# Attention scores: from one 128-row matmul to two accumulating 64-row matmuls on both row tiles

### What is the reference?

```python
scores = jnp.einsum('bhsd,bhtd->bhst', q, k) * SCALE      # 16 heads, head width 16, S = 4096
attn = jax.nn.softmax(scores, axis=-1)
out = jnp.einsum('bhst,bhtd->bhsd', attn, v)
```

### What does the change do?

The operands of the scores are laid out anew. `q_high` and `k_high` hold the four largest products' parts, `q_rest` and `k_rest` the two smallest ones and the maximum's rows; each of them once on partitions 0 to 63 and once on 64 to 127. The two copies of the queries hold different quarters of the tokens. A score of 512 queries is now two matmuls into the same bank, a `rest` one of 35 rows that starts it and a `high` one of 64 rows that ends it, both on the row tile where these queries lie; scores 0 and 2 are on one row tile, 1 and 3 on the other. The maxima are no longer issued in pairs: each waits for one free bank. Two of the four stand between the parts of scores 0 and 1, on the other row tile, and the last two follow all scores, directly ahead of the values. The row of negated maxima is copied by six transfers a round and not three, and the zero rows are gone.

```diff
-                    def max_pair(slot0, k, b, m, half):
-                        queries = slice(half * HALF + (m // NCH) * P, half * HALF + (m // NCH + 1) * P)
-                        c = (m % NCH) // HALVES * CH
-                        pe.wait_ge(sem("slot_used"), slot0 + k + 2)
-                        nc.tensor.matmul(ps[:, MB + k % MRING, :], q_low[:, b, queries], k_low[:, b, c:c + CH],
-                                         start=True, stop=True).then_inc(sem("slot_done"), 1)
-                        nc.tensor.matmul(ps[:, MB + (k + 1) % MRING, :], q_all[HIGH_ROW:P, b, queries], k_all[HIGH_ROW:P, b, HALF + c:HALF + c + CH],
+                    def maximum(slot0, k, b, m, half):
+                        x, block = 1 - m % 2, half * BLOCK + m // 2 // NCH * P
+                        rows = slice(x * ROW_TILE, (x + 1) * ROW_TILE)
+                        c = m // 2 % NCH * CH
+                        pe.wait_ge(sem("slot_used"), slot0 + k + 1)
+                        nc.tensor.matmul(ps[:, MB + k % MRING, :], q_high[rows, b, block:block + P], k_high[rows, b, c:c + CH],
                                          start=True, stop=True).then_inc(sem("slot_done"), 1)
...
+                        def operands(kt, j):
+                            x, column = j % 2, half * BLOCK + j // 2 * CH
+                            return x * ROW_TILE, slice(kt * P, (kt + 1) * P), slice(column, column + CH)
+
+                        def score_rest(kt, j):
+                            r, keys, queries = operands(kt, j)
+                            pe.wait_ge(sem("exp_done"), 4 * (it * KT + kt) + j + 1)
+                            nc.tensor.matmul(ps[:, SC + j, :], k_rest[r:r + LOW_ROWS, b, keys], q_rest[r:r + LOW_ROWS, b, queries],
+                                             start=True, stop=False)
+
+                        def score_high(kt, j):
+                            r, keys, queries = operands(kt, j)
+                            nc.tensor.matmul(ps[:, SC + j, :], k_high[r:r + ROW_TILE, b, keys], q_high[r:r + ROW_TILE, b, queries],
+                                             start=False, stop=True).then_inc(sem("score_done"), 1)
 
                         for kt in range(KT):
-                            maxima(4 * kt)
-                            for j in range(4):
-                                pe.wait_ge(sem("exp_done"), 4 * (it * KT + kt) + j + 1)
-                                nc.tensor.matmul(ps[:, SC + j, :], k_all[:, b, kt * P:(kt + 1) * P],
-                                                 q_all[:, b, half * HALF + j * CH:half * HALF + (j + 1) * CH],
-                                                 start=True, stop=True).then_inc(sem("score_done"), 1)
-                            maxima(4 * kt + 2)
+                            score_rest(kt, 0)
+                            next_maximum(4 * kt)
+                            score_high(kt, 0)
+                            score_rest(kt, 1)
+                            next_maximum(4 * kt + 1)
+                            score_high(kt, 1)
+                            score_rest(kt, 2)
+                            score_rest(kt, 3)
+                            score_high(kt, 2)
+                            score_high(kt, 3)
+                            next_maximum(4 * kt + 2)
+                            next_maximum(4 * kt + 3)
...
                             if kt:
                                 weigh_values(it, kt - 1)
```

More of the change, by code:

```diff
@@ L38 @@
 SHIFT_ROW = 32
-HIGH_ROW = 64
+LOW_ROWS = SHIFT_ROW + SPLITS
+ROW_TILE = 64
+BLOCK = T // 2 // HALVES
 HALF = T // 2
@@ L1413, in attend @@
         SLOTN = SLOT0 + SLOTS * (ROUNDS - 1) + 2
-        QM, QS = 10 * 16, 4 * 16
+        QM, QS, QR = 10 * 16, 8 * 16, 6 * 16
         with ExitStack() as s9:
[L1416 to L1419, removed]
+            q_high = sb("q_high", [P, 2, HALF], bf16, stack=s9)
+            q_rest = sb("q_rest", [P, 2, HALF], bf16, stack=s9)
+            k_high = sb("k_high", [P, 2, T], bf16, stack=s9)
+            k_rest = sb("k_rest", [P, 2, T], bf16, stack=s9)
             vst = sb("vst", [P, KT, 32], stack=s9)
@@ L1443, in head_rows @@
                         return parts[which, first:first + n, ds(h * HD, HD), tokens]
[L1445 to L1454, removed]
@@ L1456, in load_rest, with load_high @@
-                    def load_rest(h, b):
-                        for r, (q, k) in enumerate(LOW_PAIRS):
-                            sp.dma_start(q_all[r * HD:(r + 1) * HD, b, :], head_rows(0, q, 1, h, everything)).then_inc(sem("rest_loaded"), 16)
-                            sp.dma_start(k_all[r * HD:(r + 1) * HD, b, :], head_rows(1, k, 1, h, everything)).then_inc(sem("rest_loaded"), 16)
+                    everything = slice(0, T)
+                    def load_high(h, b):
+                        for x in range(2):
+                            q, k = q_high[x * ROW_TILE:(x + 1) * ROW_TILE, b, :], k_high[x * ROW_TILE:(x + 1) * ROW_TILE, b, :]
+                            mine = slice(x * HALF, (x + 1) * HALF)
+                            sp.dma_start(q[0:32, :], head_rows(0, 0, 2, h, mine)).then_inc(sem("high_loaded"), 16)
+                            sp.dma_start(q[32:48, :], head_rows(0, 1, 1, h, mine)).then_inc(sem("high_loaded"), 16)
+                            sp.dma_start(q[48:64, :], head_rows(0, 0, 1, h, mine)).then_inc(sem("high_loaded"), 16)
+                            sp.dma_start(k[0:32, :], head_rows(1, 0, 2, h, everything)).then_inc(sem("high_loaded"), 16)
+                            sp.dma_start(k[32:64, :], head_rows(1, 0, 2, h, everything)).then_inc(sem("high_loaded"), 16)
@@ new lines, in load_rest @@
+                    def load_rest(h, b):
+                        for x in range(2):
+                            mine = slice(x * HALF, (x + 1) * HALF)
+                            for r, (q, k) in enumerate(LOW_PAIRS):
+                                at = slice(x * ROW_TILE + r * HD, x * ROW_TILE + (r + 1) * HD)
+                                sp.dma_start(q_rest[at, b, :], head_rows(0, q, 1, h, mine)).then_inc(sem("rest_loaded"), 16)
+                                sp.dma_start(k_rest[at, b, :], head_rows(1, k, 1, h, everything)).then_inc(sem("rest_loaded"), 16)
@@ L1461, in shift_rows @@
                     def shift_rows(event, b, half):
                         sp.wait_ge(sem("rows_ready"), event + 1)
[L1463 to L1466, removed]
+                        for x in range(2):
+                            for r in range(SPLITS):
+                                n = BLOCK // P
+                                at = x * ROW_TILE + SHIFT_ROW + r
+                                sp.dma_start(q_rest[at:at + 1, b, half * BLOCK:(half + 1) * BLOCK].rearrange("r (t q) -> r t q", q=P),
+                                             msb[(2 * r + x) * n:(2 * r + x + 1) * n, :]).then_inc(sem("rows_loaded"), 16)
@@ L1470, in head @@
                             sp.wait_ge(sem("score_done"), 8 * KT * h + 1)
-                            sp.wait_ge(sem("max_loaded"), QM * (h + 1))
-                            load_max(h + 1, 1 - b)
+                            sp.wait_ge(sem("high_loaded"), QM * (h + 1))
+                            load_high(h + 1, 1 - b)
                             sp.wait_ge(sem("rest_loaded"), QS * (h + 1))
@@ L1477, in head @@
                             shift_rows(2 * h + 2, 1 - b, 0)
-                    load_max(0, 0)
-                    sp.wait_ge(sem("operands_cleared"), 4)
+                    load_high(0, 0)
                     load_rest(0, 0)
@@ L1487, in _ @@
                     head(H - 1, 1, last=True)
-                    sp.wait_ge(sem("rows_loaded"), 16 * SPLITS * ROUNDS)
+                    sp.wait_ge(sem("rows_loaded"), QR * ROUNDS)
                 @block.scalar
@@ L1511, in _ @@
                 def _(pool):
[L1512 to L1517, removed]
+                    c = Steps(pool, sem("ones_set"))
+                    for x in range(2):
+                        at = x * ROW_TILE + SHIFT_ROW
+                        c.add(nc.gpsimd.memset(k_rest[at:at + SPLITS, :, :], 1.0))
+                        c.wait()
                     s = Steps(pool, sem("v_init"))
@@ L1574, in sum_values @@
                         i.then_inc(sem("av_done"), 1)
-                    pe.wait_ge(sem("max_loaded"), QM)
-                    for m in range(0, MAXES, 2):
-                        max_pair(0, m, 0, m, 0)
+                    pe.wait_ge(sem("high_loaded"), QM)
+                    for m in range(MAXES):
+                        maximum(0, m, 0, m, 0)
                     turn_maxima(0, MAXES, 1)
-                    for m in range(0, AHEAD, 2):
-                        max_pair(0, MAXES + 2 + m, 0, m, 1)
-                    pe.wait_ge(sem("operands_cleared"), 4)
+                    for m in range(AHEAD):
+                        maximum(0, MAXES + 2 + m, 0, m, 1)
+                    pe.wait_ge(sem("ones_set"), 2)
```

(36 more changed lines are left out.)

### What did one profiled run look like?

The page is one execution under the profiler, slowest core; times in us unless marked ns, Lnnn a source line. Parts: engine busy times, 40 slices in busy tenths (PEclk is TensorE's granted clock), DMA queues, the critical chain, the costliest instruction groups (busy, mean ns, idle before and its releaser), DMA issues. The chain is left out here.

```text
span 4542.2 us, 76038 instructions
## 1 busy us (share of the span) xinstructions
PE 4038.0 (89%) x22076; PEld 1537.5 (34%) x22076; DVE 3514.6 (77%) x6036; ACT 2504.7 (55%) x4675; POOL 283.8 (6%) x210
## 2 busy tenths in 40 slices
PE   8973998787359999999999999999999999997878
PEld 5642665454112222222222222222222222223546
DVE  3258444168699999999999999999999999974416
ACT  1142222013217777777777777777777777784302
POOL 0014110013500000000000000000000000001001
PEclk9996998788659999999999999999999999999879
DMA  2000002802200000000000000000000000000371
GB/s 89 0 0 0 0 0 111 334 1 94 85 15 8 22 9 15 22 2 23 22 1 23 22 2 23 18 6 23 10 14 22 3 21 22 1 2 3 127 315 37
DMA packets 66485, 175.79 MB, mean 39 GB/s; under 512 B 8440, under 2 KB 33560, under 8 KB 62024
## 3 DMA queue, kind: packets, MB, share of 16 engines
q1 hardware_dynamic: 66120, 171.23, 10.9%
HBM read 154.00 MB, written 16.78 MB: 38 GB/s over the span
## 5 line engine op out<-in xcount | busy, mean ns | idle before, releaser
L1642 DVE TENSOR_REDUCE mp<-ps 128x1 f32<-128x512 f32 x4116 | 2647.6, 686 | 176.5 <-PE ps L1545 94.8
L1505 ACT ACTIVATE pb<-ps 128x512 f32<-128x512 f32 x4096 | 2112.7, 602 | 750.2 <-PE ps L1613 750.0
L1572 PE MATMUL ps<-pb,vst 128*32 128x512 f32 x8200 | 1093.9, 605 | 5.7 <-ACT pb L1505 5.7
L1613 PE MATMUL ps<-q_all,k_all 128*128 128x512 bf16 x4096 | 1065.7, 383 | 0.0
L1543 PE MATMUL ps<-k_low,q_low 64*128 64x512 bf16 x2058 | 813.6, 395 | 181.5 <-DVE mp L1642 102.3
L1545 PE MATMUL ps<-k_all,q_all 64*128 64x512 bf16 x2058 | 813.7, 395 | 0.0
L1543 PEld LDWEIGHTS ps<-k_low,q_low 64*128 64x128 bf16 x2058 | 190.9, 93 | 1486.2 <-DVE mp L1642 1365.8
L1613 PEld LDWEIGHTS ps<-q_all,k_all 128*128 128x128 bf16 x4096 | 317.7, 98 | 499.5 <-ACT pb L1505 221.6
L242 ACT ACTIVATE hT<-ps,b 128x512 f32<-128x512 f32 x128 | 88.0, 687 | 313.5 <-PE ps L266 313.5
L1572 PEld LDWEIGHTS ps<-pb,vst 128*32 128x32 f32 x8200 | 162.2, 108 | 233.0 <-ACT pb L1505 185.7
L266 PE MATMUL ps<-nT,w 128*128 128x512 f32 x512 | 228.4, 605 | 6.2 <-DMA w<-in_W 4.3
(11 more groups left out here) (314 smaller groups left out, 2712.8 us busy)
## 6 DMA issues: line engine op xcount, KB each, us to landing
ring<-in_e_W SPq DMA_DIRECT2D x16, 2048.0 KB, 18.3
ring_again<-in_e_W SPq DMA_DIRECT2D x16, 2048.0 KB, 18.3
ring<-in_e_Wg SPq DMA_DIRECT2D x8, 2048.0 KB, 22.6
ring_again<-in_e_Wg SPq DMA_DIRECT2D x8, 2048.0 KB, 22.5
qk_parts<-part SPq DMA_DIRECT2D x32, 384.0 KB, 2.6
q_all<-qk_parts SPq DMA_DIRECT2D x64, 128.0 KB, 6.2
k_all<-qk_parts SPq DMA_DIRECT2D x32, 256.0 KB
X<-in_x SPq DMA_DIRECT2D x8, 512.0 KB, 8.7
```

The source lines that it names most:

```text
L1505: nc.scalar.activation(pb[:, (4 * kt + j) % PRING, :], ps[:, SC + j, :], ACT.Exp).then_inc(sem("exp_done"), 1)
L1572: i = nc.tensor.matmul(ps[32 * j:32 * j + 32, AV, :], vst[:, kt, :], pb[:, (4 * kt + j) % PRING, :], start=(kt == 0), stop=(kt == KT - 1))
L1613: nc.tensor.matmul(ps[:, SC + j, :], k_all[:, b, kt * P:(kt + 1) * P], q_all[:, b, half * HALF + j * CH:half * HALF + (j + 1) * CH], start ...
L1642: nc.vector.tensor_reduce(mp[:, m // NCH, c:c + 1], ps[:, MB + k % MRING, :], AX.X, ALU.max).then_inc(sem("slot_used"), 1)
```

### How long did it take before?

| what | value |
|---|---|
| device time, median of 3 (lowest to highest) | 4552.13 us (4549.08 to 4556.93) |
| the profiled execution: its own time, its span | 4543.99 us, 4542.2 us |
| busy TensorE matmul / weight load | 4038.0 us (89%) / 1537.5 us (34%) |
| busy VectorE / ScalarE | 3514.6 us (77%) / 2504.7 us (55%) |
| mean granted TensorE clock, of full speed | 0.94 |
| from the start of the first full round's reductions to the next (1701.78 to 1790.61) | 88.83 us |

### Did it help?

New time over old: 0.9827, so faster.

| | before | after |
|---|---|---|
| device time, median (lowest to highest) | 4553.41 us (4549.08 to 4556.93) | 4474.43 us (4472.53 to 4476.62) |
| ratio after / before, 95% interval | | 0.9827 (0.9810 to 0.9844) |
| span of the profiled execution, its mean granted TensorE clock | 4542.2 us, 0.94 | 4474.8 us, 0.93 |
| one tile of keys, from values to values | 2.61 us | 2.50 us |
| the usual round (shortest between two `mq` reductions) | 87.28 us | 84.51 us |

A forecast was written before the change was run, and what follows sets the result against it. The prediction took a loop through the ring of three banks to bind, keeping 2.61 us a tile; 7 us off ahead of round 0, against 10 us for later first maxima and some us in the last round, gave 4552 us, within 4470 and 4640.

The forecast's parts named there:

- no clear side: Whole kernel: chances of 0.36 faster, 0.25 the same, 0.39 slower.
- way to be faster: Values in each tile: their 1.00 us hides waiting; at 0.90 the kernel would take 4455 us. No chance given.
- ways to be slower: Twelve matmuls not overlapping in pairs, or weight loads showing: 0.05 us more a tile, 50 us, 4600 us; no chance given.
- TensorE's saving: Scores and maxima of each tile: row-tiling takes 0.2 us off TensorE.
- six slots of 0.24 us: Row-tiled work of a tile, four scores' parts and four maxima: about 6 x 0.24 us, where 0.32 + 0.97 + 0.32 stood.
- The step that failed: Ring of three banks, old kernel: pair, reduction and freed bank form a binding 1.29 us loop, two turns making 2.61 us.
- The sum that the prediction made: Changed tile: 1.29 us from first to fourth maximum, 0.32 to the values, 1.00 to the next first maximum: 2.61 us.
- the loop through three banks: Changed kernel: the fourth maximum still needs the bank of the same tile's first one, 1.29 us, keeping the old 2.61 us.
- The maxima ahead of the first round: Opening stretch: only these 148 maxima go to 0.61 us each, 148 x 0.045 = 7 us off.
- the pairs' pace in a round, 0.652 us: VectorE's reductions: they average 0.652 us, as ahead of the first round, where no scores run.
- The first maximum now starts behind a score's first part, 0.01 us later, 10 us: Start of each tile: about 0.01 us later, 992 tiles long, 10 us lost.
- The last round loses some us: Last round, which has no maxima: it loses some us, with no figure given.

### Why was the prediction right and wrong?

The forecast was 4552 us as the likeliest, 4470 to 4640 us as the range, and no clear side; measured were 4474.43 against 4553.41 us. The time lies just inside the range, 4 us above its lower end, but the likeliest case was 78 us off and one step that carries the sum was wrong. That the range held was in part luck: the prediction's way to be faster was that the values' 1.00 us shrink to 0.90, and they stayed at 1.00. Nor did its ways to be slower come: the row-tiled matmuls overlapped in pairs, 0.22 us from pair to pair, with their weight loads hidden.

**Main cause of the gain: two changes of the array's tiling fewer in each tile of keys.** Before, a tile of keys went values, row-tiled pair of maxima, four full-array scores, row-tiled pair, values: four changes. Each of the three from the pair to the values costs TensorE 0.10 to 0.11 us (0.32 us from start to start where 0.22 is the pace within one kind); the one out of the values lies within their 1.00 us and was not measured apart. After, all scores and maxima are row-tiled, so two changes are left, the one into the values and the one out of them. Shown in two ways: the old kernel with the pair moved between its scores, one change more, took 99.3 us more over its 992 tiles with maxima (4584.20 against 4484.86 us, both with reductions of half a bank); and with such short reductions in both kernels TensorE's tile is 2.61 us before and 2.40 us after, 0.21 us less, at six slots of 0.22 us in either. Two rivals fell: with the first two maxima side by side ahead of the scores, and not between their parts, the kernel took 4464.62 us, so the new mixture of maxima and scores isn't the cause; and with the wait for two banks put back it took 4488.11 us at the same 2.50 us a tile, so waiting for one bank isn't either. What the 0.10 us consist of is open: at a change the weight load, 0.09 us, starts only with its matmul, and within one kind some 0.2 us ahead of it; no run separates that from a pause of the array.

**TensorE's saving came out nearly right, without its cause.** The prediction said that row-tiling takes 0.2 us a tile off TensorE; 0.21 us was measured once nothing else held it up. But it set six slots of 0.24 us against 0.32 + 0.97 + 0.32 us, which gives 0.17 us, and named no change of tiling. The 0.24 was the four scores' 0.97 us divided by four, and hides one change: a slot is 0.22 us, the old order is six of them and three changes, the new one six and one.

**The step that failed: "a pair starts at 2503.48, ... and frees the bank for the pair at 2504.77, 1.29 us later", taken as the length of a loop from maximum through reduction back to TensorE.** Those 1.29 us were TensorE's own 0.32 + 0.97 for pair and scores, which happened to be as long. With the reduction cut from 0.69 to 0.42 us the old kernel kept its 1.29 us and its 2.61 us a tile, with VectorE idle. In these ordinary tiles TensorE alone bound the kernel before; only in the few tiles of a round with more work for VectorE did shorter reductions help, by 1.5 us a round. The true loop was seen only after the change, where TensorE arrives early enough to meet it: 0.43 us from the maximum to its reduction, 0.75 us from there to the next use of the bank, 1.18 us. The sum that the prediction made, first maximum, fourth maximum, values, next first maximum, is the right one for the changed kernel; with the right term it is 1.18 + 0.32 + 1.00 = 2.50 us, the measured tile, and not 2.61. Over 992 tiles those 0.11 us would be 109 us.

**The ring gives back half.** TensorE would need 2.40 us, the tile takes 2.50, because the fourth maximum waits for the first one's bank. With reductions of half a bank in the changed kernel this wait is gone and the kernel takes 4294.26 us. That run speeds up VectorE too, but the trace after the change shows that VectorE's pace wasn't what held the tile: its reductions can follow each other every 0.60 us (76.62 us for 128), and ahead of the first one of a tile 0.69 us pass; that one starts 0.43 us behind its matmul, as it does in the old kernel with VectorE idle (0.42 us). The margin is small: four reductions at 0.60 us are 2.40 us, so by this estimate a fourth bank would gain no more than 0.10 us a tile. That wasn't tried. That the loop through three banks limits what a faster TensorE is worth was right; only its size was off.

**The maxima ahead of the first round** were forecast at 7 us off for 148 of them; the first 128 gave 12.2 us and the 20 behind them another 1.7. The row that was read for them, 29 reductions from 1569 us on, lies in a round, where scores run; the true stretch is 1235 to 1324 us, where the clock of TensorE was granted at 0.51 of full speed (over 1230 to 1345 us; the lower of its two levels, 1.2 GHz). There TensorE waited for VectorE before each pair; a reduction took 0.69 us on average and takes 0.60. Putting the wait for two banks back cost these 12 us again (88.87 against 76.62 us for 128 reductions) and left the rounds alone. By the same mistake the prediction held that the pairs' pace in a round, 0.652 us, was also that of a stretch without scores, which seemed to confirm the loop.

**"The first maximum now starts behind a score's first part, 0.01 us later, 10 us"** did not show: both start at 2501.71 in the trace after.

**The last round loses some us** was right: from the last maximum to the last score it went from 63.7 (4065.8 to 4129.5 us) to 70.5 us (3991.1 to 4061.6 us). By the windows below (us busy of TensorE, its weight loads, VectorE, ScalarE and GpSimd; granted clock last but two) ScalarE was busy 61.78 of 64 us before and is busy 61.20 of 65 after: in every second tile it now stands 0.25 us for the second part of a score. That the split of the scores alone makes the 6.8 us is likely and wasn't tested.

```profile
4070.00:4134.00 64.00, 62.41 (x385) 15.14 (x384) 1.22 (x6) 61.78 (x126) 0.00 (x0) 1.00 0.00 1
```
```profile
3995.00:4060.00 65.00, 65.00 (x488) 14.78 (x484) 1.00 (x4) 61.20 (x122) 0.00 (x0) 1.00 0.00 1
```

**From 109 us to 79.** If each of the 992 tiles gave 0.11 us, that would be 109 us. The 31 rounds gave 61.4 us in the profiled executions, and the opening 12.8, less 6.8 at the end. Two things take the rest. First, a round has about 25 ordinary tiles. The others hold VectorE's further work or the round's start, last 2.6 to 4.7 us and gave little or nothing (those where outputs are turned take 3.13 us before and 3.14 after). So the usual round fell by 2.77 us and not by 32 x 0.11 = 3.5, which makes 86 us. Second, some rounds are longer than the usual one: over the 31 rounds this excess was 23.4 us before (2729.13 less 31 x 87.28) and is 47.9 us after (2667.71 less 31 x 84.51). The six transfers of the negated maxima, twice as many as before, are not the reason: with the rows copied one tile earlier the 31 rounds took 2667.57 us, as long as without. 86 us less these 24.5 us of added excess are the 61.4. (The medians lie 79 us apart, and not 67.4, because the profiled execution of the kernel before was 9 us below its median and that of the changed kernel 2 us above.)

What goes with the longer rounds is the granted clock of TensorE. Two rounds of the kernel before, then two of the changed one (columns as above):

```profile
1675.71:1767.56 91.85, 87.51 (x518) 22.00 (x518) 83.71 (x139) 66.70 (x129) 0.30 (x1) 0.96 0.11 28
1856.36:1943.64 87.28, 84.98 (x518) 21.56 (x517) 83.52 (x139) 66.65 (x129) 0.30 (x1) 1.00 0.10 29
```
```profile
1740.33:1824.84 84.51, 82.16 (x649) 25.03 (x647) 80.93 (x139) 66.56 (x129) 0.88 (x3) 1.00 0.01 2
1824.84:1912.28 87.44, 84.73 (x649) 25.28 (x647) 81.11 (x139) 66.78 (x129) 0.29 (x1) 0.96 0.09 29
```

Behind the first round, which is at 0.90 in both, the clock fell to its lower level for a few us in 4 rounds before the change and in 13 after it, and no round of the changed kernel whose clock stayed at 1.00 is more than 0.3 us longer than the usual one. Each time TensorE had just stood at the start of a round, for 2 us in most and for 3 to 4 us in the six where its loop goes back (no releaser in the profile). Such pauses are in both kernels: at the loop's end about 3.4 us before and 3.8 after. At full clock the loop's end made a round 2.1 to 2.5 us longer (before, three of six); with the lower clock behind it, it is 4.7 to 5.9 us (after, all six). Why the clock fell behind more of them after the change wasn't tried and stays open.

### What carries over to other kernels?

Where a wait and an engine's own work end within about a tenth of a us of each other, the trace can't tell which one binds, and its label names only the semaphore that came last. Shorten the suspected one (here: a reduction over half of its columns) and see whether the start moves. On TensorE count how often the order of the program goes from full-array to row-tiled to column-tiled matmuls, and put work of one kind together, even where that splits a matmul in two: eight half-height matmuls in pairs cost the same slots as four full ones. Then ask which buffer loop the faster engine runs into next, and measure that loop where it really binds.

### What did the runs show of the hardware beyond expectation?

- A change of TensorE's tiling between full-array and row-tiled cost 0.10 to 0.11 us in either direction, and from row-tiled to the column-tiled values as much: 0.32 us from start to start where a 512-column bf16 matmul has 0.22 within one kind; 99.3 us in all for one change more a tile.
- Row-tiled matmuls on two row tiles need not be issued as a matched pair: parts of scores of 35 and 64 rows and maxima of 64 rows, with a semaphore wait on each maximum and each score's first part, still started every 0.22 us two at a time.
- A bank goes round the ring in 1.18 us: 0.43 us from the matmul's start to the reduction's, then 0.75 us from there to the next matmul into that bank, where the reduction itself is 0.69.
- A reduction of 128x512 has a record of 0.69 us, but 128 of them took 76.62 us, a start every 0.60 us: neighbouring records overlap by 0.09 us, so VectorE can look fully busy and still have time to spare.
- The granted clock fell to the lower level behind some pauses of TensorE of 2 to 4 us and not behind others of the same length; in the changed kernel a round with such a stretch took 1.4 to 2.9 us more than the usual 84.51 us, and 4.7 to 5.9 us where the end of TensorE's loop fell into it.
